# Two of 25 gathered tiles are assembled by SyncE, VectorE and ScalarE in a graph layer's edge loop

### What is the reference?

```python
h = relu(layernorm(x))                                   # x: 12500 x 64, float32
row, col = src, dst                                      # 400000 edges, sorted by dst
out = concatenate([h[row], edge_attr], axis=1)           # 400000 x 128
out = selu(out @ W1a + b1a) @ W1b + b1b
summed = segment_sum(out, col); counts = segment_sum(ones, col)
mean = summed / maximum(counts, 1)
hh = concatenate([h, mean, u[0]], axis=1)
return x + selu(hh @ W2a + b2a) @ W2b + b2b              # 12500 x 64
```

### What does the change do?

Two tiles of each chunk from the third on, tile 4 of group 2 and tile 4 of group 4, are no longer gathered. Their 256 edges are served in two other ways:

- For 48 edges SyncE reads the source node from a list into a register and issues a DMA of that one row of the table into `G`.
- For the other 208 edges the normalised nodes lie transposed in SBUF, two nodes to a column (`pairs`, 128 x 6250). An engine reads the pair's number into a register and copies that column: VectorE copies 112 columns into PSUM, and then multiplies them all by a mask `half` that keeps one node of the pair; ScalarE copies 96 columns with the mask as its scale. TensorE multiplies the columns by `W_dup` (the node half of `W1a`, twice) and adds that to the edge product in PSUM. The rest of those tiles in `G`, and the 48 columns, stay zero.

The columns for chunk c + 1 are copied during chunk c, after `Z` of each group on VectorE (24, 24, 24, 24, 16) and after the Relu of each group on ScalarE (24, 16, 16, 16, 24). VectorE derives pair numbers and masks once at the start and SyncE puts them into device memory.

```diff
 LCHUNKS = len(LN_TILES)
+LEFT_TILES = ((2, 4), (4, 4))
+LEFT = len(LEFT_TILES) * TILE
+ROWS = 48
+ROWS_AT = LEFT - TILE
+DVE_COLS = range(0, 112)
+ACT_COLS = [e for e in range(LEFT) if e not in DVE_COLS and e not in range(ROWS_AT, ROWS_AT + ROWS)]
+DVE_TURNS = (24, 24, 24, 24, 16)
+ACT_TURNS = (24, 16, 16, 16, 24)
+assert sum(DVE_TURNS) == len(DVE_COLS) and sum(ACT_TURNS) == len(ACT_COLS)
...
+        G = sb("G", [128, RING, GT * D])
+        P_st = G[:, :, :].rearrange("p s d -> p (s d)")[0:NP, 0:2 * LT * D].rearrange("p (b t d) -> p b t d", b=2, d=D)
+        pairs = sb("pairs", [128, NODES // 2])
...
+        def pair_cols(k, t0, nt):
+            first = (sum(LN_TILES[:k]) + t0) // 2
+            return pairs[:, :].rearrange("q (p t) -> q t p", t=NT // 2)[:, first:first + nt // 2, :]
...
+            def load_lists(c, par):
+                sp.dma_start(pair[par][:, :], pair_dram[bass.ds(c, 1), :]).then_inc(list_in[par], 16)
+                for j in range(2):
+                    sp.dma_start(half[j * D:(j + 1) * D, par, :], half_dram[j, bass.ds(c, 1), :].broadcast_to((D, LEFT))
+                                 ).then_inc(list_in[par], 16)
+
+            def load_row_list(c, par):
+                sp.dma_start(row[par][:, :], src_left[bass.ds(c, 1), ROWS_AT:ROWS_AT + ROWS]).then_inc(row_list_in[par], 16)
+
+            def fetch_rows(par):
+                s = par * CG + LEFT_TILES[-1][0]
+                t = LEFT_TILES[-1][1]
+                for r0 in range(0, ROWS, 16):
+                    _, listed = nc.values_load_multi_w_load_instructions(
+                        row[par][0:1, r0:r0 + 16], [mybir.EngineType.SP], min_val=0, max_val=NODES - 1,
+                        skip_runtime_bounds_check_because="src holds rows of x")
+                    for r, value in enumerate(listed):
+                        sp.dma_start(G[r0 + r:r0 + r + 1, s, t * D:(t + 1) * D], P_dram[bass.ds(value, 1), :]
+                                     ).then_inc(row_in[par], 16)
...
-            def step(c, par, n, waits=True, next_idx=True):
-
-                if next_idx:
-                    if waits:
-
-                        sp.wait_ge(g_in[(1 - par) * CG + CG - 1], n * (16 * GT))
-                    load_idx(c + 1, 1 - par)
+            def step(c, par, n, lists, waits=True, next_idx=True, next_lists=True, next_rows=True):
                 sp.wait_ge(z_ok, (c - 1) * CG)
                 load_edges(c, par)
                 if waits:
                     sp.wait_ge(nd.o, c - 2)
                 load_nodes(c - 2, par, hx_in[par])
+                if next_lists:
+                    if waits:
+                        sp.wait_ge(dve_cols, c - 2)
+                        sp.wait_ge(act_cols, c - 2)
+                        sp.sem_inc(rows_step, 1)
+                    load_lists(c + 1, 1 - par)
+                if next_idx:
+                    if waits:
+                        sp.wait_ge(g_in[(1 - par) * CG + CG - 1], n * (16 * LAST_GATHERS))
+                        sp.sem_inc(rows_step, 1)
+                    load_idx(c + 1, 1 - par)
+                sp.wait_ge(row_list_in[par], lists * 16)
+                sp.sem_inc(rows_step, 1)
+                if waits:
+                    sp.wait_ge(zg_ok, c * CG + (LEFT_TILES[-1][0] + 1 - RING))
+                    sp.sem_inc(rows_step, 1)
+                fetch_rows(par)
+                if next_rows:
+                    load_row_list(c + 2, par)
...
-                        gather(G[:, s, t * D:(t + 1) * D], P_dram, par, q * GT + t, g_in[s])
+                        if (q, t) not in LEFT_TILES:
+                            gather(G[:, s, t * D:(t + 1) * D], P_dram, par, q * GT + t, g_in[s])
...
+                used = nt // 2 * rows
+                to = hT[:, n % 2, 0:used] if gathered else pair_cols(k, t0, nt)
+                held = ps[:, n % 2, 0:used]
+                nc.scalar.copy(to, held if gathered else held.rearrange("q (t p) -> q t p", p=rows)).then_inc(hT_ok, 1)
...
+            for par in range(2):
+                for q, t in LEFT_TILES:
+                    nc.scalar.copy(G[:, par * CG + q, t * D:(t + 1) * D], zero[:, :].broadcast_to((128, D))).then_inc(blank_ok, 1)
+                nc.scalar.copy(cols[:, par, ROWS_AT:ROWS_AT + ROWS], zero[:, :].broadcast_to((128, ROWS))).then_inc(blank_ok, 1)
...
+            def fill(par, q):
+                at = sum(ACT_TURNS[:q])
+                wanted = ACT_COLS[at:at + ACT_TURNS[q]]
+                for e0, n in runs(wanted):
+                    _, listed = nc.values_load_multi_w_load_instructions(
+                        pair[par][0:1, e0:e0 + n], [mybir.EngineType.Activation], min_val=0, max_val=NODES // 2 - 1,
+                        skip_runtime_bounds_check_because="half of a row of x")
+                    for e, value in zip(range(e0, e0 + n), listed):
+                        last = nc.scalar.mul(cols[:, par, e:e + 1], pairs[:, bass.ds(value, 1)], half[:, par, e:e + 1])
+                if q == CG - 1:
+                    last.then_inc(act_cols, 1)
+
+            def exp_relu(c, par, q, first=False, fills=True):
                 slot = (par + q) % 2
                 act.wait_ge(zg_ok, c * CG + (q + 1))
                 if not (first and q < 2):
                     act.wait_ge(s_ok, c * CG + (q - 1))
+                if fills and q == 0:
+                    act.wait_ge(list_in[1 - par], 48 if isinstance(c, int) else (turn[0] + (1 + par)) * 48)
...
                 nc.scalar.activation(E[:, slot, :], Z[:, slot, :], ACT.Exp, bias=ln_alpha[:, :])
                 nc.scalar.activation(relu_ps(slot), Z[:, slot, :], ACT.Relu).then_inc(er_ok, 1)
+                if fills:
+                    fill(1 - par, q)
...
+            def pairs_and_halves():
+
+                dve.wait_ge(left_in, 16)
+                link(nc.vector.tensor_scalar(whole, left, 0.5, -0.25, ALU.mult, ALU.add))
+                link(nc.vector.tensor_scalar(whole, whole, ROUND, None, ALU.add))
+                link(nc.vector.tensor_scalar(whole, whole, -ROUND, None, ALU.add))
+                nc.vector.tensor_copy(pair_of, whole)
+                link(nc.vector.scalar_tensor_tensor(out=odd, in0=whole, scalar=-2.0, in1=left, op0=ALU.mult, op1=ALU.add))
+                nc.vector.tensor_scalar(even, odd, -1.0, 1.0, ALU.mult, ALU.add).then_inc(left_ok, 1)
...
+            def fill(par, q):
+                at = sum(DVE_TURNS[:q])
+                for e0, n in runs(DVE_COLS[at:at + DVE_TURNS[q]]):
+                    _, listed = nc.values_load_multi_w_load_instructions(
+                        pair[par][0:1, e0:e0 + n], [mybir.EngineType.DVE], min_val=0, max_val=NODES // 2 - 1,
+                        skip_runtime_bounds_check_because="half of a row of x")
+                    for e, value in zip(range(e0, e0 + n), listed):
+                        k = e - DVE_COLS[0]
+                        last = nc.vector.tensor_reduce(out=cols_ps[:, k:k + 1], in_=pairs[:, bass.ds(value, 1)], op=ALU.add,
+                                                       axis=AX.X)
+                if q == CG - 1:
+                    last.then_inc(dve_filled, 1)
+
+            def choose_halves(c, par):
+
+                dve.wait_ge(dve_filled, c - 1)
+                at = slice(DVE_COLS[0], DVE_COLS[-1] + 1)
+                nc.vector.tensor_tensor(cols[:, par, at], cols_ps, half[:, par, at], ALU.mult).then_inc(dve_cols, 1)
...
-                    dve.wait_ge(g_in[par * CG + q], gathers(c, par) * (16 * GT))
+                    dve.wait_ge(g_in[par * CG + q], gathers(c, par) * (16 * GATHERS[q]))
+                    if q == LEFT_TILES[-1][0]:
+                        dve.wait_ge(row_in[par], gathers(c, par) * (16 * ROWS))
                 dve.wait_ge(z_ok, c * CG + (q + 1))
+                if fills and q == 0:
+                    dve.wait_ge(list_in[1 - par], 48 if isinstance(c, int) else (turn[0] + (1 + par)) * 48)
+                    if not (isinstance(c, int) and c < RAW):
+                        dve.wait_ge(dve_cols, c - 1)
                 nc.vector.tensor_tensor(Z[:, slot, :], rows, z_ps(slot), ALU.add).then_inc(zg_ok, 1)
+                if fills:
+                    fill(1 - par, q)
                 dve.wait_ge(er_ok, c * CG + (q + 1))
                 nc.vector.scalar_tensor_tensor(
                     out=S[:, q, :, 0:D], in0=E[:, slot, :].rearrange("p (t d) -> p t d", d=D), scalar=ALPHA,
...
+            pairs_and_halves()
...
+                if fills and q == CG - 1:
+                    choose_halves(c + 1, 1 - par)
...
+                    held = hT[:, n % 2, p * rows:(p + 1) * rows] if ln_chunks[k][3] else pair_cols(k, t0, nt)[:, p, :]
+                    last = mm(ps[0:rows, 2 + n % 2, p * 2 * D:(p + 1) * 2 * D], held, W_pair[:, :], start=True, stop=True)
...
+                offloaded = not (isinstance(c, int) and c < RAW)
                 for t in range(GT):
                     e0 = (q * GT + t) * TILE
```

(163 more changed lines are left out.)

4 lines of the change are left out of this document (1 added, 3 removed).

### What did one profiled run look like?

How to read it: one execution, slowest core, us unless ns; L and a number is a source line. 1 busy time by engine, 2 the same in 40 slices (tenths; PEclk the granted TensorE clock), 3 DMA queues, 4 the chain that set the end, 5 groups by cost and what they waited for, 6 DMA issues and landing times.

```text
span 3925.3 us, 49055 instructions
## 1 busy us (share of the span) xinstructions
PE 2294.0 (58%) x13733; PEld 2220.8 (57%) x13733; DVE 1136.9 (29%) x3460; ACT 698.7 (18%) x1852; POOL 2949.6 (75%) x3133
## 2 busy tenths in 40 slices
PE   5856555555565555555555556555555555555555
PEld 5855555555555555555555555555555555555554
DVE  6422222222222222222322222222222222222222
ACT  5211111111111111111111111111111111111111
POOL 7777777777777777777777777777777777777775
PEclk8555555555555555555555555555555555555555
DMA  6332222232222223222222322222232222223222
GB/s 162 69 58 54 54 54 54 54 61 57 54 54 54 54 54 61 56 54 54 54 54 54 62 56 54 54 54 54 54 62 55 54 54 54 54 54 62 56 54 42
DMA packets 172671, 228.08 MB, mean 58 GB/s; under 512 B 112523, under 2 KB 112523, under 8 KB 164526
## 3 DMA queue, kind: packets, MB, share of 16 engines
q0 software_dynamic: 100000, 102.60, 14.4%
q1 hardware_dynamic: 58596, 121.06, 14.3%
q10 hardware_dynamic: 14058, 4.23, 0.9%
HBM read 218.05 MB, written 9.60 MB: 58 GB/s over the span
## 4 chain that ended last, share of the span: by engine, by line
POOL 72%; issue 24%; PE 1%; POOLq 1%; ACT 0%; DVE 0%; DMA 0%; DVEq 0%; ACTq 0%
POOL G L371 71%; POOL raw L371 1%; POOLq L393 1%; PE ps L901 0%; POOLq L394 0%; PE ps L888 0%; PE ps L855 0%; POOLq L401 0%; ACT acc L464 0%; DMA raw<-x,idx 0%; PE ps L866 0%; DVE raw L622 0%; ACT x_sb L538 0%; DMA G<-message_table,idx 0%; DMA idx<-src_t 0%
## 5 line engine op out<-in xcount | busy, mean ns | idle before, releaser
L371 POOL DMA_INDIRECT G<-message_table,idx x3075 | 2901.3, 944 | 937.2 <-issue 936.9
L901 PE MATMUL ps<-W_edge,ea 65*128 65x64 f32 x6250 | 1456.0, 420 | 1186.5 <-DMA ea<-edge_t 1185.6
L901 PEld LDWEIGHTS ps<-W_edge,ea 65*128 65x128 f32 x6250 | 1396.5, 331 | 1208.5 <-issue 1207.9
L888 PE MATMUL ps<-hot,S 128*65 128x32 f32 x6250 | 796.7, 295 | 379.7 <-DVE S L706 379.0
L888 PEld LDWEIGHTS ps<-hot,S 128*65 128x65 f32 x6250 | 751.3, 230 | 424.7 <-DVE S L706 424.5
L501 ACT ACTIVATE E<-Z,ln_alpha 128x320 f32<-128x320 f32 x625 | 350.8, 561 | 3175.0 <-DVE Z L704 3175.0
L704 DVE TENSOR_TENSOR Z<-G,ps 128x320 f32<-128x320 f32 x615 | 299.9, 488 | 1844.6 <-DMA G<-message_table,idx 1063.4
L706 DVE SCALAR_TENSOR_TENSOR S<-E,ps 128x320 f32<-128x320 f32 x625 | 304.9, 488 | 607.0 <-ACT ps L502 607.0
L502 ACT ACTIVATE ps<-Z 128x320 f32<-128x320 f32 x625 | 263.1, 421 | 0.0
L697 DVE TENSOR_TENSOR hot<-ps,dstl 128x160 f32<-128x160 f32 x625 | 201.2, 322 | 29.5 <-issue 25.5
L689 DVE TENSOR_TENSOR acc<-acc,ps 65x32 f32 x625 | 114.8, 184 | 227.5 <-issue 225.8
(11 more groups left out here) (88 smaller groups left out, 515.0 us busy)
## 6 DMA issues: line engine op xcount, KB each, us to landing
ea<-edge_t SPq DMA_DIRECT2D x125, 800.0 KB, 6.6
G<-message_table,idx POOLq DMA_INDIRECT x3075, 2.4
hx<-normed SPq DMA_DIRECT2D x125, 25.0 KB
hx<-x SPq DMA_DIRECT2D x125, 25.0 KB
out<-o_st ACTq DMA_DIRECT2D x125, 25.0 KB
idx<-src_t SPq DMA_DIRECT2D x125, 12.5 KB, 1.8
dstl<-dst_t SPq DMA_DIRECT2D x1, 1562.5 KB, 13.9
x_sb<-x SPq DMA_DIRECT2D x2, 672.0 KB
```

The lines of the kernel that those rows point to most:

```text
L371: pool.indirect_dma_start(dst_rows, None, table, bass.IndirectOffsetOnAxis(idx[par][:, tile:tile + 1], 0)).then_inc(signal, 16)
L888: last = mm(agg_ps((par + q + 1) % 2), S[:, pq, t, :], hot[:, pq, t, :], start=(t == 0), stop=(t == GT - 1))
L901: last = mm(z_ps(slot)[:, t * D:(t + 1) * D], ea[par][0:D + 1, e0:e0 + TILE], W_edge[:, :], start=True, stop=True)
```

### How fast was the old version?

| what | value |
|---|---|
| measured time, median of 3 | 3925.3 us |
| the profiled execution: its time, and its span on the core | 3927.14 us, 3925.3 us |
| GpSimd busy | 2949.6 us (75%) |
| TensorE matmul busy, weight loads | 2294.0 us (58%), 2220.8 us (57%) |
| VectorE busy | 1136.9 us (29%), 3460 instructions |
| ScalarE busy | 698.7 us (18%), 1852 instructions |
| granted TensorE clock, mean | 0.508 of 2.4 GHz |
| DMA, mean over the span | 58 GB/s |

### What was expected?

GpSimd's gathers were taken to bound the kernel: 246 fewer at 1.248 us take 307 us from 3925, giving 3618 us; about 20 us more for the start and late groups gave 3640 us, between 3605 and 3850.

### What happened to the run time?

The edit cost 56.6% of the run time.

The changed kernel takes 6146.25 us (median of 4 runs, 6143.15 to 6150.68) against 3925.2 us before (median of 4 runs, 3925.02 to 3926.89): a ratio of 1.566, with a 95% interval from 1.563 to 1.569. Forecast were 3640 us, in a range from 3605 to 3850. The sign was wrong, and the time is also 1866 us beyond the 4280 us that the prediction gave for the strongest way to the other side.

The account below looks back on a forecast made before the run.

Parts of the forecast that it names:

- the strongest way to the other side: On VectorE, a column costs 0.2 us or more, register reads not overlapping: 34.1 us per chunk, about 4280 us; slower had 0.21.
- GpSimd's gathers bound the kernel, and two fewer per chunk are worth 307 us: On GpSimd, 246 fewer gathers at 1.248 us each remove 307 us, leaving 28.7 us per chunk.
- A VectorE column costs 0.14 us all told: On VectorE, 112 columns take 15.7 us; with 8.7 us old work and about 3 us gaps, 27.4 us per chunk.
- the prediction's sum: VectorE's stream per chunk: 15.7 us columns, 8.7 us old work, about 3 us gaps, 27.4 us, just below 28.7.
- The chance of 0.21 for slower: For the whole kernel, the chance given to a slower result, against 0.76 for faster and 0.03 for the same.
- ScalarE fits with 24.4 us per chunk: On ScalarE, 96 columns at an estimated 0.2 us are 19.2 us, plus 5.2 us of old work per chunk.
- SyncE fits with about 19 us per chunk: On SyncE, 48 row DMAs at about 0.39 us each, perhaps more for register reads, stay below 28.7 us per chunk.

### Why was the prediction wrong?

**The cause.** The kernel takes 6146 us because VectorE reads 112 numbers per chunk into registers, in its own instruction stream, at 0.22 us each (3.58 us for 16, 1.82 us for 8): 25.2 us, in which it starts no other work. With the 13.0 us of the copies and some 11 us of older work and gaps a chunk takes 49 us, where two gathers fewer had left 28.7. Runs without the row fetches show it. With the reads as in the change the kernel took 6143 us. With VectorE reading one register in place of each 16 or 8, all copies kept, it took 4629 us, and ScalarE's reads held it. With both engines reading one it took 3629 us, the pace of the gathers. In the last two the copies that share a register also share its address calculation, 46 ns in the stream, so these runs take away about 5.6 us per chunk beside VectorE's 22.6 us of reads. That the reads alone, VectorE's and ScalarE's, are enough to make the kernel slower is shown from the other side: with all of them kept and one copy for each, it took 4419 us, more than the 3925 before the change.

**GpSimd's gathers bound the kernel, and two fewer per chunk are worth 307 us: right.** With 23 gathers per chunk and nothing in place of the two, the kernel took 3624 us, 303 us less than before.

**A VectorE column costs 0.14 us all told: this is the step that failed.** The prediction had put reading the pair's number and copying the column at 0.14 us together, 15.7 us per chunk. A column costs 0.116 us for the copy with its address calculation, which the estimate would have covered, and 0.22 us for its register. I had seen 0.34 us before the one addition that uses a register address, took it for a fixed latency with a wait in it, and supposed that 16 registers at a time would thin it. The time is per register: on the changed kernel 1, 8 and 16 take 0.32, 1.82 and 3.58 us. 112 x (0.116 + 0.22) is 38 us where 15.7 had been put: 22 us more, in a stream that by the prediction's sum had 1.3 us to spare. The one-register read was in the trace before, 304 ns in VectorE's stream, but one length can't tell a fixed cost from one per register, and the sum should have been made with the upper bound, 112 x 0.3 = 34 us for the reads alone.

The Trainium skill, page "Runtime: NRT & Kernel Launch", section "Instruction fetch mechanics", says that a `TENSOR_LOAD` takes about 200 ns per register, even in bulk. It says this of register loads that the runtime inserts; for the lists that this kernel reads the traces agree, with 0.224 us per register at 16.

**What the strongest way to the other side had right and wrong.** The prediction named one way to a slower kernel: register reads and address arithmetic that don't overlap with VectorE's work. That was the right mechanism, but priced at 0.2 us per column all told, hence 4280 us, where 0.34 us were measured. The chance of 0.21 for slower was too low for a term of which no row gave the price.

**ScalarE fits with 24.4 us per chunk: wrong.** A copy takes 0.192 us, as estimated at 0.2, but each read of 16 takes 3.4 us of the stream, of which 1.2 to 2.8 us were not hidden under earlier work. With VectorE's reads taken away and ScalarE left as it is, the kernel took 4629 us, about 37 us per chunk.

**SyncE fits with about 19 us per chunk: wrong.** An issue takes 0.40 us, start to start (6.46 us for 16), as read from the trace before, but three reads of 16 rows at 3.5 us and the stream's other loads bring it to 36 us, and an empty stretch of 2.8 us behind its loop's branch, once in two chunks, to 37.4. With the row fetches alone in place of the gathers the kernel took 4694 us. So each of the three replacements was too slow for a chunk of 28.7 us, and the slowest set the time: leaving out SyncE's rows from the whole change changed nothing (6143 us).

**What the prediction left aside.** The program of the changed kernel is long: 8.98 MB of instructions are fetched over the run in place of 0.08. That is a small part of the cause. Once per turn of the loop, which is two chunks, VectorE's stream is empty for 2.78 us behind the branch; in a short program (0.11 MB, all reads kept, one copy for each) it is 0.08 us at the same place. Over 61 turns this is about 170 us (an estimate) of the 2221 us that the change cost. That the time goes into fetching the loop's beginning is likely but not shown: no run changed the length of the body alone. With 5.27 MB still fetched and one register read in place of 16 or 8, the kernel ran at the pace of the gathers, since VectorE had room for the pause. TensorE's added products, the lists and SyncE's added waits cost nothing to be seen: the kernel with them and no replacement work took 3624 us.

**Shares.** The terms don't add up one by one, since the kernel takes the time of its fullest stream. Over the kernel with gathers alone (3624 us), the copies with one register read for each 16 or 8 cost 5 us, which is not clear of the spread of single runs; the reads with one copy each cost 795 us; both together, with the long loop body, cost 2519 us. The copies were free only as long as VectorE's stream was below 28.7 us.

### What carries over to other kernels?

Count an engine's instruction stream, not its busy share, when work with addresses from data is moved to it: here every address read from memory cost 0.22 us of stream, time in which VectorE and ScalarE start nothing else, while the 128-row indirect gather that it was to replace costs GpSimd 1.248 us, less than 6 such reads. Price each term with the dearest row of the kernel before until a row shows that it scales better. A long unrolled loop body can cost something at the branch, 2.8 us per turn here, which is seen only once the engine has no room. And where work is split over several engines, sum each stream by itself; the best of three helps nothing.

### What did the runs show of the hardware that I had not expected?

- The time of a register read grows with the number of registers. On VectorE 1, 8 and 16 pair numbers take 0.285, 1.82 and 3.58 us, on ScalarE 0.263, 1.7 and 3.37 us; on SyncE 16 take 3.51 us, and no other number was measured there. A single register of another list took 0.32 us on VectorE.
- Register addresses themselves are cheap. The 128x1 VectorE copies with one start every 0.116 us, with an address calculation of 46 ns in the stream before each; where 16 copies share one calculation they start every 0.06 to 0.07 us.
- ScalarE works off queued copies while its stream reads registers: behind 16 copies a read of 8 (1.7 us) left it idle for only 0.22 us.
- In a long loop the stream stood empty behind the branch once per turn: 2.78 us on VectorE and 2.56 us on ScalarE (8.98 and 5.78 MB of instructions fetched over the run), 2.77 us on SyncE (2.53 MB), against 0.08 us on VectorE with 0.11 MB. The pause did not slow the kernel of 3629 us, in which the gathers set the pace.
